# Both selective-state stages: fp32r split products for the input features, the squares summed on GpSimd before one column product, eight PSUM banks in the prologue

**Profile.** One profiled execution on the slowest core, in us unless ns is written; L12 is line 12 of the kernel. 1 busy time (PEld: TensorE's weight loads), 2 busy tenths in 40 slices (PEclk: granted clock), 3 DMA queues, 4 the chain that ended last, 5 costly groups with the idle time before them and its releaser, 6 DMA issues. The chain is left out here.

```text
span 2512.5 us, 46674 instructions
## 1 busy us (share of the span) xinstructions
PE 2146.1 (85%) x18849; PEld 1602.9 (64%) x18849; DVE 1568.4 (62%) x2963; ACT 1239.0 (49%) x2455; POOL 251.8 (10%) x235
## 2 busy tenths in 40 slices
PE   7979979799889797999878999759799665999996
PEld 5644438466645686555556766548566455999996
DVE  4433476566355897787656866787567345667773
ACT  3226714444366443655436644635478212666663
POOL 0010000000010000000000000000100011344442
PEclk9969989899889898999989999879799655999998
DMA  2010000100110002000010010000000123666663
GB/s 93 29 69 10 2 30 34 34 1 1 37 36 2 31 1 67 1 1 1 1 30 1 8 58 0 34 1 1 1 2 2 42 97 115 204 210 210 207 201 94
DMA packets 62598, 125.55 MB, mean 50 GB/s; under 512 B 16008, under 2 KB 45321, under 8 KB 62249
## 3 DMA queue, kind: packets, MB, share of 16 engines
q1 hardware_dynamic: 53578, 110.83, 13.1%
q0 software_dynamic: 8832, 12.06, 2.3%
HBM read 109.18 MB, written 15.80 MB: 50 GB/s over the span
## 5 line engine op out<-in xcount | busy, mean ns | idle before, releaser
L248 PE MATMUL ps<-all_xnT,all_w 128*128 128x512 f32 (+2 forms) x496 | 252.9, 648 | 10.0 <-DVEq L1823 5.4
L256 PE MATMUL ps<-ffn_xh,ffn_wh 128*128 128x256 f32 x644 | 185.3, 288 | 1.5 <-DVE ffn_xl L4062 1.5
L256 PE MATMUL ps<-ffn_xh,ffn_wl 128*128 128x256 f32 x644 | 183.5, 285 | 0.0
L256 PE MATMUL ps<-ffn_xl,ffn_wh 128*128 128x256 f32 x644 | 183.4, 285 | 0.0
L248 PEld LDWEIGHTS ps<-all_xnT,all_w 128*128 128x128 f32 (+2 forms) x496 | 92.0, 200 | 117.4 <-issue 105.2
L210 POOL TENSOR_TENSOR all_rstd<-all_mv,all_cst 128x4 f32<-128x4 f32 x46 | 9.4, 204 | 1563.4 <-DVE all_mv L193 1563.4
L4057 DVE TENSOR_TENSOR ffn_wl<-ffn_fresh,ffn_wh 128x1792 fp32r<-128x1792 f32 x69 | 139.4, 2023 | 26.3 <-ACT ffn_wh L3935 26.3
L1840 DVE SCALAR_TENSOR_TENSOR attn_xc<-attn_cx,all_w,attn_xc 128x512 f32<-128x512 f32 (+1 forms) x144 | 107.3, 750 | 58.1 <-ACT attn_xc L1690 54.7
L256 PEld LDWEIGHTS ps<-ffn_xh,ffn_wh 128*128 128x128 f32 x644 | 124.8, 194 | 1.9 <-DVE ffn_xl L4062 1.9
L256 PEld LDWEIGHTS ps<-ffn_xl,ffn_wh 128*128 128x128 f32 x644 | 124.8, 194 | 0.0
L256 PEld LDWEIGHTS ps<-ffn_xh,ffn_wl 128*128 128x128 f32 x644 | 124.6, 194 | 0.0
(11 more groups left out here) (460 smaller groups left out, 5746.9 us busy)
## 6 DMA issues: line engine op xcount, KB each, us to landing
ffn_fresh<-in_l3f_w SPq DMA_DIRECT2D x69, 896.0 KB, 4.8
all_w<-in_ctxT SPq DMA_DIRECT2D x8, 512.0 KB, 6.9
xattn_ctxT<-in_ctxT SPq DMA_DIRECT2D x8, 512.0 KB, 4.1
all_x<-in_x_rows SPq DMA_DIRECT2D x4, 512.0 KB, 7.4
all_x<-x_seq SPq DMA_DIRECT2D x4, 512.0 KB, 5.2
all_w<-in_ctx SPq DMA_DIRECT2D x4, 512.0 KB, 3.9
all_w<-in_l2x_o SPq DMA_DIRECT2D x1, 2048.0 KB, 9.5
all_w<-in_l2f_up SPq DMA_DIRECT2D x1, 2048.0 KB, 9.3
```

Source lines behind the costliest of these rows:

```text
L248: last = pe.matmul(out, w[:, c, n0:n1], k.xnT[:, c, a:b], start=start and c == 0, stop=stop and c == KC - 1)
L256: last = pe.matmul(out, a, b, start=start and n == 0, stop=stop and n == 2)
```

**Old kernel.**

| what | value |
|---|---|
| time, median of 3 runs | 2508.0 us (2507.78 to 2513.51) |
| profiled execution | 2514.24 us, span 2512.5 us |
| TensorE busy | 2146.1 us (85% of the span) |
| VectorE busy | 1568.4 us (62%) |
| ScalarE busy | 1239.0 us (49%) |
| GpSimd busy | 251.8 us (10%) |
| column products on sq (L2052) in both stages | 34.5 us, 256 records |

**Computes.**

```python
x = x + mixer(layernorm(x))
def mixer(x):                        # per sequence of 128 rows
    z, xBC, dt = split(x @ W_in)     # 512, 512 + 2*state, heads columns
    xBC = silu(causal_conv4(xBC) + conv_b)
    X, B, C = split(xBC)
    dt = softplus(dt + dt_bias)      # second block: clipped at 100
    A = -exp(A_log)
    # the chunked scan equals one decay matrix over the sequence
    Y = ((C @ B.T) * exp(segsum(dt * A))) @ (X * dt) + D * X
    g = Y * silu(z)
    y = g * rsqrt(mean(g * g) + 1e-5) * norm_w
    return y @ W_out
```

**Change tried.** The weights W_in and the transposed input are each split into a part rounded to fp32r and a rest; a feature product becomes three fp32r products (high x high, high x low, low x high). ScalarE writes the high parts, VectorE the rests. After the square, GpSimd adds the four blocks of sq down to one in two steps, and one column product is left of four. The output products wait for y, not for sq, and ScalarE squares ahead of the next sequence's similarity and decay. Group 0 is made with all eight banks, in a new order. Several buffers move into the weights' arena; y takes xnT's place.

```diff
+    winh = k.sb("win_high", [P, KC, m.cols], F32R)
+    winl = k.sb("win_low", [P, KC, m.cols], F32R)
+    xh = k.sb("xh", [P, KC, T], F32R)
+    xl = k.sb("xl", [P, KC, T], F32R)
+    reused = arena[:, 0:KC * m.cols]
...
-    FIRST = [("turn", 0, 0), ("turn", 0, 1), ("dt", 0), ("conv", 0, 0), ("conv", 0, 1), ("conv", 0, 2)]
+    FIRST = [("turn", 0, 0), ("turn", 0, 1), ("conv", 0, 0), ("dt", 0), ("conv", 0, 1), ("conv", 0, 2), ("conv", 0, 3)]
     FIRST += [("sums", 0, n) for n in range(SETS)]
-    FIRST += [("conv", 0, 3), ("gate", 0, 0), ("gate", 0, 1), ("conv", 0, 4), ("gate", 0, 2), ("conv", 0, 5), ("gate", 0, 3)]
-    order = FIRST + [("rows", 0)]
+    FIRST += [("conv", 0, 4), ("conv", 0, 5)] + [("gate", 0, c) for c in range(IC)]
+    order = [("rows", 0)]
...
-    jobs = Turns(k, k.psum[4:6], order)
+    first_jobs = Turns(k, [k.psum[b] for b in (4, 5, 6, 7, 0, 1, 2, 3)], FIRST, "first_")
+    later_jobs = Turns(k, k.psum[4:6], order)
...
+            def add_squares(q):
+                pool.wait_ge(*sq_ready(0, q + 1))
+                pool.tensor_tensor(sq[:, 0:2, :], sq[:, 0:2, :], sq[:, 2:4, :], ALU.add).then_inc(sq_half.sem, 1)
+                pool.wait_ge(*sq_half(0, q + 1))
+                pool.tensor_tensor(sq[:, 0, :], sq[:, 0, :], sq[:, 1, :], ALU.add).then_inc(sq_summed.sem, 1)
+
+            norm.pool(pool, 0)
+            norm.pool(pool, 1)
+            for q in range(BATCH):
+                add_squares(q)
+                if q % TG == 3 and q // TG + 2 <= last_group:
+                    norm.pool(pool, q // TG + 2)
...
         def _(act):
+            act.wait_ge(*own)
+            act.activation(winh[:, :, FEATURES], v["win"][:, :, FEATURES], ACT.Copy).then_inc(win_high.sem, 1)
...
             turn(0, 0)
             turn(0, 1)
+            act.activation(winh[:, :, GATES], v["win"][:, :, GATES], ACT.Copy).then_inc(win_high.sem, 1)
             pad(0, 0)
...
-            gate(0, 0)
-            gate(0, 1)
             pad(0, 4)
-            gate(0, 2)
             pad(0, 5)
-            gate(0, 3)
+            for c in range(IC):
+                gate(0, c)
...
+                square(q)
                 if q + 1 < BATCH:
                     similarity(q + 1)
                     for i in range(PU):
                         decay(PT * (q + 1) + i)
-                square(q)
...
-            norm.vector(dve, 0)
+            def rest(g, u):
+                key = ("turn", g, u)
+                at = slice(u * 2 * P, (u + 1) * 2 * P)
+                dve.wait_ge(*xh_ready(0, 2 * g + u + 1))
+                dve.tensor_tensor(xl[:, :, at], jobs(key).bank(key).rearrange("p (c t) -> p c t", c=KC),
+                                  xh[:, :, at].bitcast(F32), ALU.subtract).then_inc(xl_ready.sem, 1)
+                dve.wait_ge(*xl_ready(0, 2 * g + u + 1))
+                dve.sem_inc(jobs(key).freed(key), 1)
+
+            def weights_rest(n, part):
+                dve.wait_ge(*win_high(0, n + 1))
+                dve.tensor_tensor(winl[:, :, part], v["win"][:, :, part], winh[:, :, part].bitcast(F32),
+                                  ALU.subtract).then_inc(win_low.sem, 1)
+
+            norm.stats(dve, 0)
             dve.wait_ge(*own)
+            weights_rest(0, FEATURES)
+            norm.normalize(dve, 0)
+            rest(0, 0)
+            rest(0, 1)
+            conv(0, 0)
+            weights_rest(1, GATES)
+            dve.wait_ge(*win_low(0, 2))
             step_bias(0)
-            conv(0, 0)
...
+                    if key[0] == "turn":
+                        rest(*key[1:])
...
                 for t in range(TG):
-                    last = project_rows(pe, k, jobs.bank(key)[:, t * H:(t + 1) * H], v["win"], m.dt_at, m.dt_at + H, t)
+                    for c in range(KC):
+                        last = three(pe, jobs(key).bank(key)[:, t * H:(t + 1) * H], (xh, xl), (winh, winl), (slice(None), c, cols(t)),
+                                     (slice(None), c, slice(m.dt_at, m.dt_at + H)), c == 0, c == KC - 1)
...
+            def features(out, at, n):
+                for c in range(KC):
+                    last = three(pe, out, (winh, winl), (xh, xl), (slice(None), c, slice(at, at + n)),
+                                 (slice(None), c, slice(None)), c == 0, c == KC - 1)
+                return last
...
             def project_out(q):
-                pe.wait_ge(*sq_ready(0, q + 1))
+                pe.wait_ge(*y_ready(0, q + 1))
...
-                for c in range(IC):
-                    last = pe.matmul(O[:, D:D + 1], sq[:, c, :], k.c["ones"][:, 0:1], start=False, stop=c == IC - 1,
-                                     skip_group_check=True)
-                last.then_inc(out_psum.sem, 1)
+                pe.wait_ge(*sq_summed(0, q + 1))
+                pe.matmul(O[:, D:D + 1], sq[:, 0, :], k.c["ones"][:, 0:1], start=False, stop=True,
+                          skip_group_check=True).then_inc(out_psum.sem, 1)
...
             for key in FIRST:
                 JOBS[key[0]](*key[1:])
+            for key in FIRST[-len(first_jobs.banks):]:
+                first_jobs.wait_freed(pe, key)
```

More of the change, by code:

```diff
@@ L1458, in __init__ @@
         self.dt_at = 2 * INNER + 2 * state
+        self.row_width = INNER if self.width == P else 2 * INNER
     def views(self, arena):
@@ L1465, in views @@
                         ("dt_bias", self.heads), ("A_log", self.heads), ("D", IC),
-                        ("wo", IC * D), ("skip", INNER)):
+                        ("wo", IC * D), ("skip", INNER), ("sq", INNER), ("dtH", TG * self.heads), ("negA", self.heads), ("xdt", 2 * self.row_width)):
             out[name] = arena[:, at:at + n]
@@ L1473, in views @@
         out["skip"] = out["skip"].rearrange("p (c n) -> p c n", c=IC)
+        out["xdt"] = out["xdt"].rearrange("p (s c n) -> p s c n", s=2, c=IC)
+        out["sq"] = out["sq"].rearrange("p (c n) -> p c n", c=IC)
+        out["dtH"] = out["dtH"].rearrange("p (t h) -> p t h", t=TG)
+        assert at <= arena.shape[1]
         return out
@@ L1576, in mixer @@
     xc = k.sb("xc", [P, 2, C, T])
-    dt = k.sb("dt", [P, 2, TG, H])
-    dtp = k.sb("dtp", [P, TG, H])
     dtA = k.sb("dtA", [P, TG, H, 1])
[L1580 to L1583, removed]
+    dtp = dtA[:, :, :, 0]
+    dtH = v["dtH"].unsqueeze(3)
+    negA = v["negA"].unsqueeze(1)
+    steps_x = reused[:, 0:TG * H * KINDS].rearrange("p (t h n) -> p t h n", t=TG, h=H)
+    at = TG * H * KINDS
+    part = reused[:, at:at + SETS * T].rearrange("p (s t) -> p s t", s=SETS)
+    at += SETS * T
     w = k.sb("w", [P, SETS, T], F32R)
@@ L1586, in mixer @@
     e = k.sb("e", [P, SLOTS_E, HP, P])
[L1587 to L1590, removed]
+    gm = reused[:, at:at + 2 * P].rearrange("p (s n) -> p s n", s=2)
+    at += 2 * P
+    dt = reused[:, at:at + 2 * TG * H].rearrange("p (s t h) -> p s t h", s=2, t=TG)
+    assert at + 2 * TG * H <= KC * m.cols
+    xdt = v["xdt"]
+    y = k.xnT.rearrange("p a (b n) -> p a b n", b=IC)
+    sq = v["sq"]
     wo, skip = v["wo"], v["skip"]
@@ L1628, in mixer, with jobs @@
     norm = Norm(k, (4, 5))
-    jobs = Turns(k, k.psum[4:6], order)
+    first_jobs = Turns(k, [k.psum[b] for b in (4, 5, 6, 7, 0, 1, 2, 3)], FIRST, "first_")
+    later_jobs = Turns(k, k.psum[4:6], order)
+    FEATURES, GATES = slice(m.conv_at, m.cols), slice(0, m.conv_at)
+    def jobs(key):
+        return first_jobs if key in FIRST else later_jobs
+    win_high = Signal(k, "win_high")
+    win_low = Signal(k, "win_low")
+    xh_ready = Signal(k, "xh_ready")
+    xl_ready = Signal(k, "xl_ready")
+    sq_half = Signal(k, "sq_half")
+    sq_summed = Signal(k, "sq_summed")
     rates_ready = Signal(k, "rates_ready")
@@ L1666, in _ @@
             pool.tensor_scalar(before[:, :], k.c["strict"], PAST, None, ALU.mult).then_inc(padding_set.sem, 1)
-            for g in range(GROUPS):
-                norm.pool(pool, g)
+            def add_squares(q):
[9 more added lines that the diff above has]
+                    norm.pool(pool, q // TG + 2)
         @block.scalar
         def _(act):
+            act.wait_ge(*own)
+            act.activation(winh[:, :, FEATURES], v["win"][:, :, FEATURES], ACT.Copy).then_inc(win_high.sem, 1)
             act.preload_act_table_set("natural_log_exp_and_others")
-            act.wait_ge(*own)
             act.activation(negA[:, 0, :], v["A_log"], ACT.Exp).then_inc(rates_ready.sem, 1)
@@ L1678, in turn @@
                 key = ("turn", g, u)
-                jobs.wait_full(act, key)
-                act.activation(k.xnT[:, :, u * 2 * P:(u + 1) * 2 * P],
-                               jobs.bank(key).rearrange("p (c t) -> p c t", c=KC), ACT.Copy).then_inc(jobs.freed(key), 1)
+                jobs(key).wait_full(act, key)
+                act.activation(xh[:, :, u * 2 * P:(u + 1) * 2 * P],
+                               jobs(key).bank(key).rearrange("p (c t) -> p c t", c=KC), ACT.Copy).then_inc(xh_ready.sem, 1)
             def pad(g, c):
```

(84 more changed lines are left out.)

**Outcome.** The kernel now needs 1.7% less time.

The changed kernel takes 2467.49 us (median, 2465.22 to 2471.95) against 2510.43 us (2507.78 to 2513.51) of the kernel before in the same series: a ratio of 0.9834, 95% interval 0.9815 to 0.9852, or 42.9 us less. The profiled execution took 2471.95 us, with a span of 2470.2 us; TensorE is busy 2104.4 us (85%), VectorE 1589.3 (64%), ScalarE 1240.4 (50%), GpSimd 293.8 (12%).

A forecast was written before the change was run, and what follows sets the result against it. TensorE was taken to bound both stages: 2 x (11 - 3 + 10) + 8 = 44 us gained, less 10 us for VectorE and prologues, leaves 34 us: 2474 us, range 2450 to 2498.

The forecast's parts named there:

- TensorE work taken away: In both selective-state stages: 11 us from projections, less 3 for step-size products, plus 10 from column products, per stage.
- The waits for the squares: Both stages: 29.2 us of TensorE waiting for ScalarE's square of y would shrink, giving 8 us back.
- the output products waiting for y: Both stages: output products start on y, while square and GpSimd sums run beside their 1.9 us, so waits shrink.
- TensorE was to set the pace in both stages: Steady stretches: TensorE busy 20.00 and 18.57 of 20 us, so work taken off it mostly comes off the time.
- VectorE's 14.79 of 20 us: Second stage's steady stretch: VectorE's busy time before the change, against TensorE's 18.57; the added subtractions would bring it close.
- 0.38 us per feature tile: Projections: fp32r products save 0.38 us per feature tile; thirty tiles in the steady groups give 11 us per stage.
- 0.6 us per column sum: Column products: two records remain of eight, saving about 0.6 us for each of 16 sequences, 10 us per stage.
- The step-size products: Each group: 16 records become 24 short ones, costing perhaps 1 us more per group, 3 us back per stage.
- Prologues and VectorE, 10 us against it: VectorE gets two subtractions per group, prologues the splitting of weights; 10 us are taken off the expected gain.
- The way to end slower: Square, GpSimd additions and semaphore hops outlast output products; TensorE idles 1.5 us more in 32 sequences; slower overall: chance 0.06.
- about 2520 us: Whole time in the slower case, with prologues also growing by 5 us each and VectorE swallowing the projection gain.

**Why the forecast time was right, and which of its steps were not.**

The forecast was 2474 us (2450 to 2498); 2467.49 us were measured. The total was right, its make-up was not: it gave 36 of its 44 us to TensorE work taken away and 8 to waits, and it is nearly the other way round. Below, the last group of a stage is its last four sequences, in which no features of a next group are made, and the steady groups are the stretch from the first to the twelfth addition to x.

**Main cause.** ScalarE squares y ahead of the next sequence's similarity and decays instead of behind them. With this one line moved in the kernel before, and all products, additions and waits as they were, the kernel took 2478.1 us against 2506.43, a ratio of 0.9883 (0.9866 to 0.9899); the whole change has 0.9834. Of the 36.0 us that the two stages lost by their traces, this line alone gives 26.3. With the output products waiting for y as well, in another series, the stages lost 23.8 us but the whole only 16 (ratio 0.9936, 0.9915 to 0.9956), so the line's share of the total is less sure than its share of the stages. In the kernel before, y of a last-group sequence of the second stage was done at 1244.03 us, the square began at 1247.25 behind 1.94 us of decays, and TensorE stood 2.56 us.

**The waits for the squares were to shrink and give 8 us back: the mechanism was right, the size was not.** The term should have been about 26 us. Of the 29.2 us of waits, 14.3 lay in the last groups and 14.9 in the steady ones; the moved line took 19.9 away, of which 5.2 came back in the second stage as waits for weighed exponents. Most of the rest of the gain is the clock, which the forecast did not count. In the first stage's last group TensorE's granted clock, a mix of 1.2 and 2.4 GHz, was 0.82 before: it fell to half at 653.4 us, right behind a wait of 1.21 us, and at 670.5 us, right behind one of 1.20 us. With the order changed alone it was 1.00, and about 150 records took 22.89 us of TensorE instead of 29.67. By this stretch the Trainium skill's rule (page "TensorE: Matmul & The Clock Gate", section "What's actually happening"), that "the default state is throttled, and activity releases the throttle", agrees with the trace. The forecast also put the gain down to the output products waiting for y; the square's earlier place is enough by itself for most of it.

**TensorE was to set the pace in both stages, so that what is taken off it comes off the time: true in the first stage, false in the second.** This step failed. In the second stage's steady groups the order with the GpSimd additions and one column product took 180.1 us and the split products alone 178.4, against 179.2 before, with TensorE's busy time down from 163.61 us to 158.67 and 156.94 and the granted clock unchanged at 0.98. The whole change took 181.7 us there, with TensorE busy 158.57. VectorE's 14.79 of 20 us had been read as slack; that held for the stretch that was read, while from the fifth addition to x VectorE was busy 19.11 of 20 us in the kernel before. The change also adds to VectorE's time: GpSimd's additions alone raised it from 141.09 us to 144.52 in these groups, with no VectorE operation added.

What fits the runs is two paths of nearly one length, TensorE's own and one through VectorE's weighing and taps, TensorE's products and ScalarE's decays. Leaving 13.5 us of VectorE work out of the changed kernel gained 16.1 us (165.6). Leaving it out of the kernel before gained nothing (181.1 us), but its clock fell from 0.98 to 0.94 in that run, which may hide some 5 us, so this half of the argument is not shown. In the changed kernel TensorE waited 15.0 us for weighed exponents, and its clock in these groups was 0.94 as well; three of its six falls came behind a row of such waits of 0.2 to 0.9 us. So part of what the second stage did not gain went to the clock.

**0.38 us per feature tile, 0.6 us per column sum: right as sizes, worth less than half.** The split products alone gained 6.0 us in the first stage's steady groups (forecast 8) and 0.8 in the second's. The column sums gained 7.2 us in the first stage (4.8 steady, 2.4 last) and 3.4 in the second's last group; in its steady groups the kernel with them took 3.6 us more than with the new order alone. The step-size products cost 0.9 us a group more, as forecast.

**Prologues and VectorE, 10 us against it: too much for the prologues.** They went from 59.4 to 58.1 and from 68.4 to 68.5 us, with the splitting of the weights in them. That the total came out near is luck: the work was put 26 us too high, the waits 18 too low, and the 10 us taken off covered the difference. The median fell by 42.9 us, of which the two stages have 36.0 by the traces; the rest lies in code that the change does not touch.

**The way to end slower** (GpSimd's additions end later than the output products) did not come: in a last-group sequence of the second stage the additions end at 1215.52 us and the column product starts at 1216.64, straight behind the output products. Its "about 2520 us" does not follow from its own terms: 1.5 us in each of 32 sequences and 5 us in each prologue are 58 us more, and with the projection gain gone and no waits saved only the 20 us of column products stand against them, about 2546 us.

**What to carry to other kernels.**

A short result that another engine waits for belongs ahead of long work for the next iteration in an engine's program order; look for it where the loop has nothing else to fill the wait, and count the clock that the wait costs as well as the wait. Before taking work off the fullest engine, follow one iteration through all engines: if a second path has nearly the same length, the saving may show only once both are cut. An experiment that leaves work out of the second engine, in the kernel before and in the changed one, tests this in two runs, as long as the granted clock of the stretch is the same in what is compared. And read an engine's slack over a whole group: 20 us of the second stage showed VectorE busy 14.79 us, another 20 us 19.11.

**What was not expected of the hardware.**

Some of VectorE's operations on SBUF got longer where GpSimd added beside them. Weighing 128 x 512 elements took a median of 0.693 us in the first stage's last group before and 0.952 us after (0.941 with the new order, the additions and one column product alone), where GpSimd's second addition (0.46 us) falls into it:

```profile
636.01 0.46 POOL L1698 TENSOR_TENSOR all_w<-all_w 128x128 f32<-128x128 f32 x1
636.07 0.95 DVE L1907 TENSOR_TENSOR attn_e<-attn_e,all_w 128x512 f32<-128x512 f32 x1 [1.00 <-ACT attn_e L1761]
```

The Trainium skill (page "GPSIMD Engine Reference", section "Specifications") says that the two engines share SBUF interfaces, with contention for VectorE instructions that have two SBUF inputs; this pair of rows agrees, 0.26 us for 0.46 us of GpSimd work. In the second stage's steady groups the weighing kept its 1.22 us; there other operations grew with the additions, such as one on 128 x 128 elements from 0.29 us to 0.80, 3.4 us of VectorE's time in all. What this costs the whole change was not measured by itself.
